# Expert rows transposed three tiles ahead, products moved in front of the waits for decays, and x of Wo loaded two tiles ahead

**Profile.** The page is one execution under the profiler, slowest core; times in us unless marked ns, Lnnn a source line. Parts: engine busy times, 40 slices in busy tenths (PEclk is TensorE's granted clock), DMA queues, the critical chain, the costliest instruction groups (busy, mean ns, idle before and its releaser), DMA issues.

```text
span 1171.9 us, 20679 instructions; the slowest of 8 cores (1160.5 to 1171.9 us)
## 1 busy us (share of the span) xinstructions
PE 1015.0 (87%) x5569; PEld 501.7 (43%) x5678; DVE 659.1 (56%) x1342; ACT 566.0 (48%) x1157; POOL 206.6 (18%) x236
## 2 busy tenths in 40 slices
PE   3889978788989988998899989688999999989982
PEld 1344435444444444443444434334444444444441
DVE  4048855543667357843796311125777777757762
ACT  4354545444554455544343211206666666757762
POOL 6000001010110010001042420101222322222311
PEclk9899998799999998999999999899999999989996
DMA  9990005340352363318434899826654454444444
GB/s 208 206 231 4 37 20 137 63 102 24 100 126 73 73 122 77 90 55 150 76 107 163 243 345 333 286 81 154 130 97 83 81 93 98 82 82 82 82 60 69
DMA packets 52262, 138.42 MB, mean 118 GB/s; under 512 B 6784, under 2 KB 19120, under 8 KB 51600
## 3 DMA queue, kind: packets, MB, share of 16 engines
q0 software_dynamic: 32560, 85.05, 37.7%
q10 hardware_dynamic: 11808, 26.22, 6.8%
q1 hardware_dynamic: 7776, 25.69, 6.3%
HBM read 129.38 MB, written 61.71 MB: 163 GB/s over the span
## 4 chain that ended last, share of the span: by engine, by line
PE 56%; issue 14%; DVE 11%; DMA 9%; ACT 6%; DVEq 1%; ACTq 1%; POOLq 0%; POOL 0%; SPq 0%
PE pb L1163 11%; PE pb L1211 9%; PE pb L1335 9%; PE pb L1298 7%; DMA out<-s_y,s_list 6%; PE pb L1182 5%; PE pb L1197 4%; PE pb L1249 3%; PE pb L1256 2%; ACT s_z L1729 2%; DMA s_xr<-x_tm 2%; DVE s_xgT L2274 2%; PE pb L1095 1%; PE pb L1238 1%; DVE s_bn L1749 1%
## 5 line engine op out<-in xcount | busy, mean ns | idle before, releaser
L1335 PE MATMUL pb<-s_we,s_xgT 128*128 x586 | 143.9, 389 | 33.8 <-DVE s_rf L1756 24.2
L1375 PE MATMUL pb<-s_we,s_hT 128*128 x623 | 148.3, 381 | 0.0
L1211 PE MATMUL pb<-s_wv,s_xnT 128*128 128x512 bf16 x561 | 140.6, 395 | 3.9 <-ACT s_L L1566 0.8
L1298 PE MATMUL pb<-s_wo,s_ogl 128*128 128x512 bf16 x563 | 133.6, 389 | 7.6 <-DVE s_xr L2229 5.6
L1163 PE MATMUL pb<-s_wg,s_xnT 128*128 128x512 bf16 x562 | 131.6, 389 | 7.7 <-ACT s_silu L1599 6.9
L2028 DVE SCALAR_TENSOR_TENSOR s_W<-s_W,s_eb,pb 128x512 bf16<-128x512 bf16 x144 | 101.0, 742 | 41.9 <-PE pb L1256 40.8
L1712 ACT ACTIVATE s_hT<-pb,s_gbs 128x128 bf16<-128x128 bf16 x312 | 116.4, 458 | 5.7 <-PE pb L1362 5.7
L1335 PEld LDWEIGHTS pb<-s_we,s_xgT 128*128 128x128 bf16 x624 | 61.9, 99 | 114.9 <-issue 54.9
L2542 POOL DMA_INDIRECT out<-s_y,s_list x39 | 61.8, 1584 | 256.6 <-DVE s_rf L1756 239.1
L1729 ACT ACTIVATE s_z<-pb,s_rf 128x512 bf16<-128x512 f32 x78 | 56.4, 773 | 99.2 <-DVE s_rf L1756 99.2
L1163 PEld LDWEIGHTS pb<-s_wg,s_xnT 128*128 128x128 bf16 x576 | 56.9, 100 | 77.0 <-issue 13.7
(11 more groups left out here) (198 smaller groups left out, 1465.1 us busy)
## 6 DMA issues: line engine op xcount, KB each, us to landing
wb_d<-W POOLq DMA_DIRECT2D x32, 512.0 KB, 8.4
s_we<-wb_d ACTq DMA_DIRECT2D x64, 256.0 KB, 7.4
s_xr<-x_tm ACTq DMA_DIRECT2D x18, 512.0 KB, 5.1
out<-s_xr SPq DMA_DIRECT2D x18, 512.0 KB, 4.7
s_ogl<-og_d SPq DMA_DIRECT2D x16, 512.0 KB
s_x<-x_tm POOLq DMA_DIRECT2D x12, 512.0 KB, 5.5
og_d<-s_ogT POOLq DMA_DIRECT2D x12, 512.0 KB
s_wg<-Wg POOLq DMA_DIRECT2D x4, 1024.0 KB, 25.0
```

Source lines behind the costliest of these rows:

```text
L1211: t = e.matmul(out=bk[bi], lhsT=s_xnT[(b + 1) % 2][:, dc, i * 128:(i + 1) * 128], rhs=s_wv[:, h, dc, :], start=(dc == 0), stop=(dc == NDC ...
L1298: e.matmul(out=bk[bi], lhsT=s_ogl[par][:, vc // 4, c * 4 + vc % 4, :], rhs=s_wo[:, vc, dm * 512:(dm + 1) * 512], start=(vc == 0), stop=False)
L1335: t = e.matmul(out=bk[bi], lhsT=s_xgT[s % 4][:, dc, :], rhs=slots.window(("w", s, hf), s_we[0][dc], 512), start=(dc == 0), stop=(dc == NDC ...
L1375: e.matmul(out=bk[bi], lhsT=s_hT[s % 2][:, dc, :], rhs=slots.window(("w", s, hf), s_we[1][dc], 512), start=(dc == 0), stop=False)
```

**Old kernel.**

| | us |
|---|---|
| median of 3 runs | 1173.2 |
| profiled execution | 1173.43 |
| its span on core 0, the slowest | 1171.9 |
| its span on core 1 | 1161.3 |
| core 0: TensorE busy | 1015.0 (87%) |
| core 0: VectorE busy | 659.1 (56%) |
| core 0: ScalarE busy | 566.0 (48%) |
| core 0: TensorE busy from 791.72 to 1142.35 | 318.45 of 350.63 |

**Reference program.**

```python
def gla(x):                        # x normalised, [4, 4096, 1024]
    q, k, v = x @ Wq, x @ Wk, x @ Wv
    g = log_sigmoid(x @ Wgk1 @ Wgk2 + bgk2) / 16
    # per head: S_t = exp(g_t) * S_(t-1) + k_t^T v_t;  o_t = scale * q_t @ S_t
    o = o * rsqrt(mean(o * o) + EPS) * rms_w
    return (o * silu(x @ Wg)) @ Wo
def moe(x):
    top2, weights = softmax_top2(x @ gate_W + gate_b)
    # expert e: layernorm(relu(layernorm(x @ W1[e] + b1[e])) @ W2[e] + b2[e])
    return sum(weights * expert_out) + x
out = x + gla(layernorm(x)) + moe(layernorm(x))
```

**Modification.** Seven things move; the arithmetic stays. In the experts the gather goes six slots ahead instead of three and the transpose three instead of one; three of the four gather buffers lie at other addresses, which are free before the end of Wo, so the first three gathers are issued after 12 tiles of Wo; at slot n-1 the rectifier is one piece. The load of x for Wo goes two tiles ahead. In `walk_state` the first transposed decays of a block come behind the transposes and products of the block. In `walk_unit` the transposes of normalised rows come after the fourth product and not the first, the output transposes at the end of the V loop, and with the fourth head the side piece comes before the attention pieces. The end of the first block's last unit moves into the walk over G.

```diff
@@ -38,7 +38,7 @@
 KB = 1024
 NSLOT = 2 * NT + NE - 1
 NS1 = 2 * (NT - BASE[1]) + NE - 1
-SB = NS1 - 3
+SB = NS1 - 6
 ORDER = [PBASE[b] + i for b in reversed(range(NB)) for i in range(PTILES[b])]
 
 
@@ -272,12 +272,14 @@
     for b in (3, 2, 1, 0):
         n, m = b - 1, b - 2
         for i in range(PTILES[b]):
-            E.p_ET(b, i)
             if i == 0 and b:
                 for k in range(PTILES[n]):
                     E.p_T(n, k)
+            if i:
+                E.p_ET(b, i)
             E.p_K(b, i, 0)
-            E.p_mul(b, i, 0)
+            if i:
+                E.p_mul(b, i, 0)
             if b and i == 0:
                 E.p_gk(n)
             elif b and i < 3:
@@ -285,17 +287,22 @@
                 E.p_L1(n, 4 * i - 1)
                 E.p_scan(n, 2 * i - 2)
             E.p_K(b, i, 1)
-            E.p_mul(b, i, 1)
             if b and i < 2:
                 E.p_L1(n, 4 * i)
                 E.p_L1(n, 4 * i + 1)
+            if i == 0:
+                E.p_ET(b, 0)
+                E.p_mul(b, 0, 0)
+            E.p_mul(b, i, 1)
             if b and i in (1, 2):
                 E.p_scan(n, 2 * i - 1)
             if m >= 0:
-                if 1 <= i <= PTILES[m]:
-                    E.p_nm(PBASE[m] + i - 1)
-                if i < PTILES[m]:
-                    E.p_st(PBASE[m] + i)
+                for k in ((), (0,), (1, 2), (3,))[i]:
+                    if k < PTILES[m]:
+                        E.p_nm(PBASE[m] + k)
+                for k in ((0,), (1, 2), (3,), ())[i]:
+                    if k < PTILES[m]:
+                        E.p_st(PBASE[m] + k)
             elif b == 0:
                 if i:
                     E.m_nm(BASE[1])
@@ -304,8 +311,6 @@
                 E.p_M(0, ((b + 1, 2 * i - 2), (b + 1, 2 * i - 1)), b == NB - 2 and i == 1, False)
             elif b == 0:
                 E.p_M(0, ((1, 2 * i), (1, 2 * i + 1)), False, False)
-        if m >= 0 and PTILES[m] == 4:
-            E.p_nm(PBASE[m] + 3)
         if b == 1:
             E.m_load(BASE[1])
             E.m_load(BASE[1] + 1)
@@ -358,8 +363,6 @@
     for h in range(H):
         walk_unit(E, 0, h)
     walk_G(E, 1)
-    E.end(H - 1)
-    E.out(H - 1)
     walk_OT(E, H - 1)
 
 
@@ -398,6 +401,9 @@
         if 2 <= g < 2 + n:
             for j in range((g - 2) * m // n, (g - 1) * m // n):
                 gla_piece(E, u, j)
+        if b == 1 and E.flag1 and g == 5:
+            E.end(u)
+            E.out(u)
     E.g_marked(b)
 
 
@@ -438,12 +444,10 @@
     u, ns = 4 * b + h, sides(b, h)
     m = 1 + TILES[b] if h else 0
     if h == 3 and u + 1 < NU:
-        if j == 0:
-            E.A(u - 1)
-        elif j <= ns:
-            side(E, b, h, j - 1)
+        if j < ns:
+            side(E, b, h, j)
         else:
-            E.C(u - 1, j - 1 - ns)
+            gla_piece(E, u - 1, j - ns)
     elif j < m:
         gla_piece(E, u - 1, j)
     else:
@@ -469,7 +473,7 @@
         else:
             E.K(u, g - 2)
         E.scatter()
-        if g == 0:
+        if g == 3:
             turned(E, b, h)
         for j in range(g * m // 4, (g + 1) * m // 4):
             piece(E, b, h, j)
@@ -491,8 +495,8 @@
                 E.scan(u + 1, i)
             if i == min(2, nt - 1):
                 E.gates_b(u + 1)
-        if o is not None and i < TILES[o // 4] // 2:
-            E.OT(o, i)
+        if o is not None and i >= nt - TILES[o // 4] // 2:
+            E.OT(o, i - nt + TILES[o // 4] // 2)
     if o is not None:
         E.put(o)
     if h:
@@ -525,6 +529,8 @@
         q = g // 2
         if g % 2 == 0:
             E.wo_head(q)
+        if g == 4:
+            E.wo_load(4)
         E.wo_half(q, g % 2)
         if g < 2:
             E.OT(u - 1, g)
@@ -550,8 +556,8 @@
         if q == 10:
             E.fit()
         E.wo_head(q)
-        if q + 1 < NT:
-            E.wo_load(q + 1)
+        if q + 2 < NT:
+            E.wo_load(q + 2)
         if 3 <= q < 7:
             E.load_e(0, 4 * q - 12, 4 * q - 8)
         elif 7 <= q < 11:
@@ -567,8 +573,8 @@
 def walk_step(E, s, n):
 
     own, th = s < n, 1 <= s <= n
-    if 7 <= s + 3 < n:
-        E.gather(s + 3)
+    if s + 6 < n:
+        E.gather(s + 6)
     if own:
         E.z1(s)
     if th:
@@ -577,20 +583,22 @@
         E.norm2(s - 3)
     if own:
         E.stats1(s)
-    if th:
+    if th and s != n - 1:
         E.relu(s - 1, 0, 4)
     if own:
         E.r1(s)
     if s >= 3:
         E.y(s - 3)
-    if s + 1 < n:
-        E.xpose(s + 1)
+    if s + 3 < n:
+        E.xpose(s + 3)
     if own:
         E.nb1(s)
-    if th:
+    if th and s != n - 1:
         E.relu(s - 1, 4, NDC)
     if own:
         E.zh(s)
+    if th and s == n - 1:
+        E.relu(s - 1, 0, NDC)
     if 2 <= s < n + 2:
         E.z2(s - 2)
         E.stats2(s - 2)
@@ -734,7 +742,8 @@
     s_b1 = view("s_b1", [128, NE * D], BF16, U + 80 * KB)
     s_b2 = at("s_b2", [128, D], BF16, U + 88 * KB)
     s_y = [at(f"s_y{i}", [128, D], F32, O_K + (8 + 4 * i) * KB) for i in range(2)]
-    s_xg = [at(f"s_xg{i}", [128, D], BF16, O_Q + 2 * i * KB) for i in range(4)]
+    s_xg = [at(f"s_xg{i}", [128, D], BF16, o)
+            for i, o in enumerate((U + 90 * KB, U + 92 * KB, U + 94 * KB, O_Q))]
     s_xgT = [at(f"s_xgT{i}", [128, NDC, 128], BF16, O_Q + (8 + 2 * i) * KB) for i in range(4)]
     s_z1 = [at(f"s_z1{i}", [128, D], BF16, U + (64 + 2 * i) * KB) for i in range(2)]
     s_zh = [at(f"s_zh{i}", [128, D], BF16, U + (68 + 2 * i) * KB) for i in range(2)]
@@ -2522,8 +2531,10 @@
                     e.wait_ge(*d_xs0[tc % 2].at("xn", tc))
                 for tc in (NT - 2, NT - 1):
                     e.wait_ge(*d_xs[tc % 2].at("xn", tc))
+                self.wait_att()
+                e.wait_ge(*d_z.last())
+            if s == 3:
                 e.wait_ge(*pe.at("wo", NT - BASE[1] - 1, 1))
-                e.wait_ge(*d_z.last())
             if s >= 4:
                 e.wait_ge(*pe.at("xgT", s - 4))
             e.indirect_dma_start(
@@ -2682,14 +2693,17 @@
         E.zero_rows()
         walk_blocks(E)
         walk_wo_start(E)
-        walk_wo(E, 4, NT - BASE[1])
-        for s in range(4):
+        walk_wo(E, 4, 12)
+        for s in range(3):
             E.gather(s)
-        E.xpose(0)
+        E.load_b2()
+        walk_wo(E, 12, NT - BASE[1])
+        E.gather(3)
         either(E, 1, wo_own, lambda E: walk_wo(E, NT - BASE[1], NT), E.skip)
         E.wo_done()
-        E.load_b2()
-        for s in range(4, 7):
+        for s in range(3):
+            E.xpose(s)
+        for s in range(4, 6):
             E.gather(s)
         E.load_vec(2)
         for s in range(SB):
```

**Estimate beforehand.** Both kinds of cores must shrink; TensorE limits the even core's expert steps but for one hole each. Gains of 45 us there take 1173 to 1128 us (range 1108 to 1147), with the odd core at about 1125.

**Effect.** Run time went down by 3.5%.

The kernel takes 1130.5 us against 1172.7: a ratio of 0.965 (95% interval 0.963 to 0.967). The forecast was 1128, in a range of 1108 to 1147. In some executions the clock of some cores was lower and the time up to 13% longer; the medians of this document include those, the ratios leave them out. The two kinds of cores have changed places.

What follows compares the result with a forecast made beforehand.

Steps and rivals of the forecast that it cites:

- The expert step: Expert loop: transposing three tiles ahead removes TensorE's 0.70 us hole per step; 20 and 5 us gained even core, 16 odd.
- The fear that the normalisations could not keep up: Expert loop: sums, normalisation and rectifier of neighbouring tiles must keep up with a shorter step; hence 20 and 5 us counted.
- The state stage: Odd core, 21.7 us ahead of transposed decays, 12.4 behind ScalarE's exponentials: products put behind those exponentials gain 7 us.
- Attention: Both cores: turning normalised rows later inside a unit hides part of 15.7 us waiting for ScalarE; 8 us gained.
- Wo: Even core: early gathers take most of a 9.0 us hole, x two tiles ahead most of 5.6 us; 12 together.
- the queue behind the stores, which the forecast feared: Loading x two tiles ahead makes ScalarE's queue wait for stores, expert weights late: 10 to 15 us added, about 1185; slower 0.03.
- Which core ends last: Even core falls to 1128 us, odd to about 1125, so neither holds the other up much.

**Why the time came out near the forecast, and the reasons only in part.**

The main cause of the shorter time is the expert loop: with the transposes and gathers of its rows at their old distance the kernel takes 1161.3 us, against 1130.5 with the change. Next is the order inside attention: 1145.1 us with only the transposes of the normalised rows put back behind the first product, 1142.0 with only the output transposes and the order of the pieces put back. Against them works the new order of the state stage: with its old order alone the kernel takes 1120.8 us. The time is that of the odd cores, which have all four parts; the even ones, without the state stage, end some 20 us earlier.

**The expert step: right.** The forecast read a hole of 0.7 us ahead of each step's first product as the wait for VectorE's copy of the next tile, which stood last in its queue, although the trace named another VectorE instruction. With the rows transposed and copied three tiles ahead the hole is gone, the step falls from about 9.0 to 8.23 us, and TensorE is busy all of it; with the old distance put back the hole of 0.6 to 0.7 us and the step of 9.0 to 9.1 us return. On core 0 the stage is 31.0 us shorter (25 were forecast), on core 1 21.6 (16). The fear that the normalisations could not keep up was unfounded: on core 1 VectorE and ScalarE were busy for 31.8 and 29.6 of the 40 us from 860 to 900. It was right to go by the code's waits where the releaser in the trace was only the nearest event.

**The state stage: wrong in sign.** The forecast said that products put ahead of the wait for decays would hide 7 of its 21.7 us. The stage became 12 to 13 us longer on every odd core. Its error was to take the products put in front as free to start; two things were missed. The first is that what was put in front waits too. Timeline of core 1, before and then after, at the start of the same block (L961 and L970 are transposed decays, L923 and L932 transposes of rows, L978 and L987 products with Wk):

```profile
89.55 1.01 PE L961 MATMUL pb<-c_id,p_E 128*128 128x128 bf16 x8 [11.54 <-ACT p_E L1459]
90.35 1.91 PE L923 MATMUL pb<-c_id,p_xtm 128*128 128x128 bf16 x16
...
93.83 1.89 PE L978 MATMUL pb<-s_wk,p_xT 128*128 128x512 bf16 x8
...
99.44 0.61 PE L961 MATMUL pb<-c_id,p_E 128*128 128x128 bf16 x8
```

```profile
82.88 1.01 PE L932 MATMUL pb<-c_id,p_xtm 128*128 128x128 bf16 x8 [4.17 <-ACT p_L L1451]
86.19 1.01 PE L932 MATMUL pb<-c_id,p_xtm 128*128 128x128 bf16 x8 [2.31 <-ACT p_xtm L1429]
92.40 1.86 PE L932 MATMUL pb<-c_id,p_xtm 128*128 128x128 bf16 x16 [5.19 <-ACT p_xT L1440]
94.06 2.96 PE L987 MATMUL pb<-s_wk,p_xT 128*128 128x512 bf16 x8
...
100.74 0.61 PE L970 MATMUL pb<-c_id,p_E 128*128 128x128 bf16 x8
104.45 0.61 PE L970 MATMUL pb<-c_id,p_E 128*128 128x128 bf16 x8 [3.10 <-ACT p_ET L1480]
```

Before, one hole of 11.54 us stood ahead of the decays, and the product followed at 93.83. After, holes of 4.17, 2.31 and 5.19 us stand ahead of the transposes, all three released by ScalarE, and it follows at 94.06. ScalarE's timeline in the kernel after shows why:

```profile
88.79 1.32 ACT L1468 ACTIVATE p_E<-p_L,s_nb 128x512 bf16<-128x512 f32 x2
90.02 1.23 ACT L1429 ACTIVATE p_xtm<-p_x,s_rsp 128x1024 bf16<-128x1024 f32 x1
91.15 1.00 ACT L1440 ACTIVATE p_xT<-pb 128x1024 bf16<-128x1024 bf16 x1
...
102.14 1.15 ACT L1458 ACTIVATE p_L<-p_L,c_cv 128x1024 f32<-128x1024 f32 x1
103.19 1.00 ACT L1480 ACTIVATE p_ET<-pb 128x1024 bf16<-128x1024 bf16 x1
```

The copy that empties the transposes' bank of TensorE's results (p_xT, 91.15) stands in ScalarE's queue behind the exponentials of the decays (p_E, 88.79) and a normalisation (p_xtm, 90.02), and starts only as these end. The Trainium skill, on the page "TensorE: Matmul & The Clock Gate", section "Architectural detail: the array is 16× 32×32, not 1× 128×128", states that ScalarE works off its queue strictly in order; these rows agree. So the transposes moved ahead of the wait for ScalarE gained nothing here, since they wait for ScalarE themselves.

The second is the loss itself. The decays of the first two tiles now follow one another directly, and both go through one bank: the second waited 3.10 us at 104.45 until ScalarE had emptied it (p_ET, 103.19), and ScalarE came to that only behind its work on the next block's decays (p_L, 102.14). So it went in three of the four blocks of this loop (3.10, 3.10 and 2.36 us); the rest of the 12.7 us are waits of fourth tiles, which stay. With the first decays moved forward, right behind the block's first product, and nothing else changed in the code, that wait fell from 12.7 to 4.2 us, the stage from 242.1 to 229.8 us and the kernel to 1119.4 us. The transposes waited as long as before that move. So the loss is the wait for one bank and what followed from it: in the state stage TensorE's idle time had risen by 8.7 us and its busy time by 4.5 for the same work, and of the 12.3 us that the move gave back 6.1 are idle time and 6.2 busy time. Whether the product between the two decays or the earlier place of ScalarE's copy does it was not tried apart. Beyond that the new order gains nothing clear of noise: 1119.4 us so, 1120.8 with the old loop.

**Attention: right in direction, too small.** The forecast counted 8 us for turning the normalised rows later and nothing for the output transposes. The stage got 21.2 us shorter on core 1 and 20 on the mean of the odd cores. Of that mean about 12 are the rows and 8 to 9 the output transposes and pieces, by the two runs that put one of them back. So the second term was put at nothing without a reason, and the first counted idle time only: with the rows put back alone core 1 has 6.2 us more idle time in the stage, near the 8, but also 4.7 us more busy time for the same products. Timeline of core 1 before:

```profile
300.96 1.04 PE L1182 MATMUL pb<-s_xnT,s_wq 128*128 128x256 bf16 x8
305.99 1.01 PE L1068 MATMUL pb<-c_id,s_xtm 128*128 128x128 bf16 x8 [4.00 <-ACT s_xtm L1522]
...
309.73 1.87 PE L1182 MATMUL pb<-s_xnT,s_wq 128*128 128x256 bf16 x8 [0.20 <-DVE s_qg L1971]
```

After the holes of 4.00 and 1.52 us eight products of 256 columns took 1.87 us; ahead of them eight such products took 1.04. The granted clock was 1.00 from 300.9 to 302.0 and 0.50 from 309.7 to 311.6, the higher and the lower of the two levels (2.4 and 1.2 GHz). The Trainium skill, on the page "TensorE: Matmul & The Clock Gate", section "What's actually happening", has the clock at half its rate when the array has not been busy, and at its full rate when it has; these rows agree. Over the stage idle time fell by 11.9 us and busy time by 9.3, and the granted clock rose from 0.96 to 0.98.

**Wo: half right.** Of the 12 us counted on the even core the 9.0 us hole at the first gather is gone. The 5.6 us wait for x stayed (5.9 us), so loading it two tiles ahead did not take it away. ScalarE's timeline on core 0 at that wait, before and then after (L1659 issues a load of x, L1657 and L1666 scale what has come):

```profile
699.45 1.24 ACT L1657 ACTIVATE s_xr<-s_xr,s_rs 128x1024 f32<-128x1024 f32 x1 [13.61 <-DMA s_xr<-x_tm]
```

```profile
660.47 0.34 ACTq L1659 DMA_DIRECT2D s_xr<-x_tm  x1
...
679.17 0.34 ACTq L1659 DMA_DIRECT2D s_xr<-x_tm  x1
...
681.83 1.24 ACT L1666 ACTIVATE s_xr<-s_xr,s_rs 128x1024 f32<-128x1024 f32 x1 [16.93 <-issue]
```

Before, the scaling waited for a load that was issued at 684.67 and landed 14.7 us later. After, its load was issued at 660.47 and landed 19.4 us later, with the DMA engines busy throughout (a share of 0.98 to 1.04 from 650 to 690). And ScalarE stood still until 679.17, where it issues the next load: by the code that load waits for the store of two tiles before, and this store, issued at 657.94, landed 21.2 us later. So the queue behind the stores, which the forecast feared, did show. It did not cost the 10 to 15 us that were named: the stretch from the first product with Wo to the experts is 8.3 us shorter on core 0. How much of the wait that stayed is the queue and how much the slow transfers was not tried apart. On the odd core the hole at the first gather fell from 6.2 to 1.6 us.

**Which core ends last: missed.** Both kinds were forecast at about 1125 to 1128. The even cores came to 1104 to 1109, because experts and attention gave more; the odd ones stayed at 1126 to 1131, because the state stage took back what the others gave. Two errors of opposite sign, attention too small and the state stage of the wrong sign, left the time within 2.5 us of the forecast: that it came so near is luck.

**What to carry to other kernels.**

Before moving work in front of a wait, follow the work's own results: where they left through the engine that is waited for, the hole moved, and where two users of one bank came to stand together, it grew. Before issuing a load earlier, look at what the load itself waits for: here it was a store. Count a hole of TensorE with the matmuls behind it, at the clock they ran at, and not by its idle time alone. Where cores do different work, make the sum for each kind, since a gain on the kind that ends first buys nothing.

**What the runs showed that was not expected.**

The same 2326 matmuls of the attention stage took 411.1 us of TensorE before and 401.8 after, with nothing changed but the order: 9.3 of the 21.2 us that the stage gained on that core are a shorter busy time, with the granted clock at 0.98 and not 0.96. And in the kernel before all cores had ended within 12 us of each other (1160.5 to 1171.9); the change set the two kinds 20 us apart, and moving the first decays forward alone brings that back to about 10 (1108.5 us on core 0, 1118.4 on core 1).
